# Unpacking the first expert layer's 4-bit weights inside the first mixing stage

### What is the reference?

```
ek = exp(min(f, 30)); ekv = ek * f
forward:  a = a * decay + ekv;  b = b * decay + ek      # nf, df
backward: the same from the end                        # nb, db
euk = exp(min(u + f, 30))
num = nf + nb - ekv + euk * f
den = df + db - ek + euk
h = sigmoid(x) * num / max(den, 1e-8) * (0.8 + 0.2 * tf)
```

```
codes = packed[..., :, None, :] >> (4 * arange(8)) & 15
weight = FP4_LUT[codes] * repeat(scales, 128)
# 16 experts and a shared one; gate_up 512 x 768, down 384 x 512 each
out = sum over the 4 chosen experts of w_e * swiglu(h @ gate_up[e]) @ down[e], plus the shared expert
```

### What does the change do?

`factors_stage` now comes first, and `open_stage` replaces the two unpackings and the mixing. Each of its 8 turns holds two tiles of the mixing and, for two experts, the unpacking of gate_up (at the head of the turn) and of down (after the floor of the first tile); the seventeenth expert is unpacked behind the last turn. Words, scales and outputs of the unpacking have one buffer each instead of two, and masks and codes share theirs between gate_up and down. The scales of two experts are one DMA instead of one for each group. Loads and stores of the unpacking are all issued by SyncE; the loads of f are now issued by GpSimd. The mixing drops four buffers: the exponentials, the inverse and its refinement work in place. In the diff, the removed body of `unpack_stage`, which is printed above, is cut.

```diff
--- before.py
+++ after.py
@@ -137,51 +137,117 @@
             dve.tensor_copy(grid(factor[:, :]), per_b(tfs))
 
 
-def mix_stage(nc, name, xT, x_in, hT, ident, f_dram, decay_of, bonus_of, factor_of):
-
-
+class Unpack:
+
+
+    def __init__(self, s, name, experts, words_dram, scales_dram, out_dram, mags, signs, mag_mask, sign_mask):
+        self.s, self.words_dram, self.scales_dram, self.out_dram = s, words_dram, scales_dram, out_dram
+        self.mags, self.signs, self.mag_mask, self.sign_mask = mags, signs, mag_mask, sign_mask
+        self.G, self.N = scales_dram.shape[0] // experts, words_dram.shape[1]
+        self.W = 16 * self.G
+        self.words, self.scales = s.sb(f"{name}_words", [P, self.N], INT32), s.sb(f"{name}_scales", [P, self.N])
+        self.out = s.sb(f"{name}_out", [P, 8, self.N])
+        self.loaded, self.stored, self.step, self.unpacked = (
+            s.sem(f"{name}_{n}") for n in ("loaded", "stored", "step", "unpacked"))
+
+    def load(self, sp, n, count=2):
+        rows, groups = count * self.W, count * self.G
+        sp.dma_start(self.words[0:rows, :], self.words_dram[bass.ds(n * 2 * self.W, rows), :]).then_inc(self.loaded, 16)
+        sp.dma_start(self.scales[0:rows, :],
+                     self.scales_dram[bass.ds(n * 2 * self.G, groups), :].unsqueeze(1).broadcast_to([groups, 16, self.N]))\
+          .then_inc(self.loaded, 16)
+
+    def unpack(self, dve, n, count=2):
+        rows, N, mag, sign = count * self.W, self.N, self.mags, self.signs
+        w = self.words[0:rows, :]
+        masked = lambda m: m[0:rows, :].broadcast_to([rows, N])
+        part = lambda m: m[0:rows, 0:N]
+        dve.wait_ge(self.loaded, 32 * n + 32)
+        dve.scalar_tensor_tensor(part(mag[0]), w, 2, masked(self.mag_mask), ALU.logical_shift_left, ALU.bitwise_and)
+        dve.scalar_tensor_tensor(part(sign[0]), w, 4, masked(self.sign_mask), ALU.logical_shift_left, ALU.bitwise_and)
+        dve.scalar_tensor_tensor(part(mag[1]), w, 2, masked(self.mag_mask), ALU.logical_shift_right, ALU.bitwise_and)
+        dve.tensor_tensor(part(sign[1]), w, masked(self.sign_mask), ALU.bitwise_and).then_inc(self.step, 1)
+        dve.wait_ge(self.step, 2 * n + 1)
+        for odd in range(2):
+            last = dve.tensor_tensor(part(mag[odd]), part(mag[odd]), part(sign[odd]), ALU.bitwise_or)
+        last.then_inc(self.step, 1)
+        self.s.apart(dve, self.step, 2 * n + 2)
+        if not isinstance(n, int) or n > 0:
+
+            self.s.apart(dve, self.stored, 16 * 2 * self.G * n)
+        for odd in range(2):
+            codes = part(mag[odd]).bitcast(FP8).rearrange("p (n b) -> p b n", b=4)
+            last = dve.scalar_tensor_tensor(self.out[0:rows, odd::2, :], codes, 64.0,
+                                            self.scales[0:rows, :].unsqueeze(1).broadcast_to([rows, 4, N]), ALU.mult, ALU.mult)
+        last.then_inc(self.unpacked, 1)
+
+    def store(self, sp, n, count=2):
+        for e in range(count):
+            dst = self.out_dram[bass.ds(2 * n + e, 1), :, :].rearrange("e (a r) (k n) -> k r (e a) n", r=16, k=self.G)
+            for k in range(self.G):
+                rows = slice(16 * (self.G * e + k), 16 * (self.G * e + k + 1))
+                sp.dma_start(dst[k], self.out[rows, :, :]).then_inc(self.stored, 16)
+
+
+def open_stage(nc, name, xT, x_in, hT, ident, f_dram, decay_of, bonus_of, factor_of, experts, packed):
+
+
+
+    PAIRS = experts // 2
     LAST = TILES // 2 - 1
     with Stage(nc, name) as s:
-        f, fm, um, ek, ekv, euk, euv, nf, nb, df, db, den, logs, tmp, rec, exact = (
-            s.sb(n, [P, 2, SEQ]) for n in ("f", "fm", "um", "ek", "ekv", "euk", "euv", "nf", "nb", "df", "db",
-                                           "den", "logs", "tmp", "rec", "exact"))
+        f, ek, ekv, euk, euv, nf, nb, df, db, den, tmp, rec = (
+            s.sb(n, [P, 2, SEQ]) for n in ("f", "ek", "ekv", "euk", "euv", "nf", "nb", "df", "db",
+                                           "den", "tmp", "rec"))
         ps_num, ps_den = ([s.ps(f"{n}{j}", [P, SEQ]) for j in range(2)] for n in ("ps_num", "ps_den"))
         f_in = [s.sem(f"f_in{j}") for j in range(2)]
         clipped, exps, products, sigmoids, scans = (s.sem(n) for n in ("clipped", "exps", "products", "sigmoids", "scans"))
         den_sums, num_sums, floored, inverted = (s.sem(n) for n in ("den_sums", "num_sums", "floored", "inverted"))
         tmp_done, h_done, refined = s.sem("tmp_done"), s.sem("h_done"), s.sem("refined")
+        mags, signs = ([s.sb(f"{n}{odd}", [P, 768], INT32) for odd in range(2)] for n in ("mag", "sign"))
+        mag_mask, sign_mask = s.sb("mag_mask", [P, 1], INT32), s.sb("sign_mask", [P, 1], INT32)
+        masks = s.sem("masks")
+        gate_up, down = (Unpack(s, n, experts, *part, mags, signs, mag_mask, sign_mask)
+                         for n, part in zip(("gate_up", "down"), packed))
         block = s.block()
 
         @block.sync
         def _(sp):
-            for j in range(2):
-                sp.dma_start(f[:, j, :], f_dram[:, j * SEQ:(j + 1) * SEQ]).then_inc(f_in[j], 16)
-            with sp.Fori(1, TILES // 2) as i:
-                for j in range(2):
-                    n = 2 * i + j
-
-                    sp.wait_ge(products, 2 * n - 2)
-                    sp.dma_start(f[:, j, :], f_dram[:, bass.ds(n * SEQ, SEQ)]).then_inc(f_in[j], 16)
+            gate_up.load(sp, 0)
+            down.load(sp, 0)
+
+            def turn(i, count):
+                for unit in (gate_up, down):
+                    sp.wait_ge(unit.unpacked, i + 1)
+                    unit.load(sp, i + 1, count)
+                    unit.store(sp, i)
+            turn(0, 2)
+            with sp.Fori(1, PAIRS - 1) as i:
+                turn(i, 2)
+            turn(PAIRS - 1, 1)
+            for unit in (gate_up, down):
+                sp.wait_ge(unit.unpacked, PAIRS + 1)
+                unit.store(sp, PAIRS, 1)
+            for unit in (gate_up, down):
+                sp.wait_ge(unit.stored, 16 * unit.G * experts)
 
         @block.scalar
         def _(act):
             def exponents(i, j):
                 n = 2 * i + j
                 act.wait_ge(clipped, 2 * n + 1)
-                after(act, products, 2 * n - 2)
-                act.activation(ek[:, j, :], fm[:, j, :], ACT.Exp).then_inc(exps, 1)
+                act.activation(ek[:, j, :], ek[:, j, :], ACT.Exp).then_inc(exps, 1)
                 act.wait_ge(clipped, 2 * n + 2)
-                after(act, den_sums, n - 1)
-                act.activation(euk[:, j, :], um[:, j, :], ACT.Exp).then_inc(exps, 1)
+                act.activation(euk[:, j, :], euk[:, j, :], ACT.Exp).then_inc(exps, 1)
 
             def invert(i, j):
                 n = 2 * i + j
                 act.wait_ge(floored, n + 1)
 
                 after(act, tmp_done, n - 1)
-                act.activation(logs[:, j, :], den[:, j, :], ACT.Ln).then_inc(inverted, 1)
+                act.activation(rec[:, j, :], den[:, j, :], ACT.Ln).then_inc(inverted, 1)
                 act.wait_ge(inverted, 2 * n + 1)
-                act.activation(rec[:, j, :], logs[:, j, :], ACT.Exp, scale=-1.0).then_inc(inverted, 1)
+                act.activation(rec[:, j, :], rec[:, j, :], ACT.Exp, scale=-1.0).then_inc(inverted, 1)
 
             act.preload_act_table_set(SIGMOID)
             act.wait_ge(x_in, 16)
@@ -219,15 +285,31 @@
                 after(pool, num_sums, n - 1)
                 pool.tensor_tensor(euv[:, j, :], euk[:, j, :], f[:, j, :], ALU.mult).then_inc(products, 1)
 
+            def load_f(i, j):
+                n = 2 * i + j
+
+                after(pool, products, 2 * n - 2)
+                pool.dma_start(f[:, j, :], f_dram[:, bass.ds(n * SEQ, SEQ)]).then_inc(f_in[j], 16)
+
+            load_f(0, 0)
+            load_f(0, 1)
             pool.wait_ge(sigmoids, TILES)
             make_products(0, 0)
+            load_f(1, 0)
             make_products(0, 1)
+            load_f(1, 1)
             make_h(0, 0)
-            with pool.Fori(1, LAST + 1) as i:
+            with pool.Fori(1, LAST) as i:
                 make_products(i, 0)
+                load_f(i + 1, 0)
                 make_h(i - 1, 1)
                 make_products(i, 1)
+                load_f(i + 1, 1)
                 make_h(i, 0)
+            make_products(LAST, 0)
+            make_h(LAST - 1, 1)
+            make_products(LAST, 1)
+            make_h(LAST, 0)
             make_h(LAST, 1)
 
         @block.tensor
@@ -254,10 +336,11 @@
         def _(dve):
             def clip(i, j):
                 n = 2 * i + j
+
                 dve.wait_ge(f_in[j], 16 * i + 16)
-                after(dve, exps, 2 * n - 2)
-                dve.tensor_scalar(fm[:, j, :], f[:, j, :], 30.0, None, ALU.min).then_inc(clipped, 1)
-                dve.tensor_scalar(um[:, j, :], f[:, j, :], bonus_of[:, bass.ds(n, 1)], 30.0, ALU.add, ALU.min)\
+                after(dve, den_sums, n - 1)
```

(38 more changed lines are left out.)

### What did one profiled run look like?

How to read it: one execution, slowest core, us unless ns; L and a number is a source line. 1 busy time by engine, 2 the same in 40 slices (tenths; PEclk the granted TensorE clock), 3 DMA queues, 4 the chain that set the end, 5 groups by cost and what they waited for, 6 DMA issues and landing times. The chain is left out here.

```text
span 3446.5 us, 46077 instructions
## 1 busy us (share of the span) xinstructions
PE 2182.8 (63%) x8935; PEld 1130.9 (33%) x8936; DVE 2084.6 (60%) x3308; ACT 1231.0 (36%) x2532; POOL 1607.5 (47%) x1810
## 2 busy tenths in 40 slices
PE   0004661299999999941411068888567767559996
PEld 0001231155555555520201034444233333323332
DVE  5667962188888888855675446556367777711111
ACT  0003210154444444410011057777666666411111
POOL 0003524565655665656057446666634544223332
PEclk9999875599999999975655589999788888779998
DMA  7972045557567665446733266656453222059996
GB/s 210 210 169 66 24 200 215 218 153 198 145 203 211 174 209 143 120 132 188 311 103 115 78 210 208 184 172 200 130 171 107 79 53 69 14 139 262 261 258 169
DMA packets 230746, 558.59 MB, mean 162 GB/s; under 512 B 75773, under 2 KB 100990, under 8 KB 223108
## 3 DMA queue, kind: packets, MB, share of 16 engines
q1 hardware_dynamic: 144868, 317.70, 29.3%
q0 software_dynamic: 61744, 187.20, 19.8%
q10 hardware_dynamic: 24048, 52.70, 6.4%
HBM read 636.95 MB, written 289.52 MB: 269 GB/s over the span
## 5 line engine op out<-in xcount | busy, mean ns | idle before, releaser
L1630 PE MATMUL tiles_ps_g<-tiles_wgu,tiles_xgT 128*128 (+1 forms) x2056 | 617.9, 437 | 29.3 <-issue 12.8
L1649 PE MATMUL tiles_ps_y<-tiles_wd,tiles_midT 128*128 (+2 forms) x1222 | 512.6, 537 | 0.5
L1630 PEld LDWEIGHTS tiles_ps_g<-tiles_wgu,tiles_xgT 128*128 128x128 f32 (+2 forms) x2056 | 282.3, 144 | 226.4 <-issue 105.6
L2049 POOL TENSOR_TENSOR all_hT<-all_hT 128x512 f32<-128x512 f32 x192 | 326.1, 1708 | 55.8 <-DVE all_hT L1974 48.3
L1598 POOL DMA_DIRECT2D l_y_rows<-tiles_y x289 | 162.3, 561 | 297.5 <-DVE tiles_y L1752 277.0
L833 POOL DMA_INDIRECT l_x_rows<-send_rows,send_picked x208 | 212.1, 1019 | 139.2 <-DVE send_picked L801 76.1
L1630 PE MATMUL tiles_ps_u<-tiles_wgu,tiles_xgT 128*128 x776 | 266.1, 486 | 0.0
L1015 POOL DMA_INDIRECT l_x_rows<-chain_rows,chain_picks x128 | 133.1, 1040 | 273.5 <-DVE chain_run L1377 239.4
L1693 ACT ACTIVATE tiles_sil<-tiles_ps_g 128x384 f32<-128x384 f32 (+1 forms) x161 | 68.4, 425 | 490.4 <-PE tiles_ps_u L1630 314.3
L1649 PEld LDWEIGHTS tiles_ps_y<-tiles_wd,tiles_midT 128*128 128x128 f32 (+2 forms) x1222 | 170.2, 150 | 161.9 <-issue 136.2
L1583 POOL DMA_INDIRECT out_rows<-tiles_y,tiles_ids x64 | 91.2, 1425 | 261.4 <-DMA out_rows<-tiles_y,tiles_ids 236.6
(11 more groups left out here) (327 smaller groups left out, 4828.1 us busy)
## 6 DMA issues: line engine op xcount, KB each, us to landing
tiles_wgu<-l_gate_up SPq DMA_DIRECT2D x97, 1536.0 KB
tiles_wd<-l_down SPq DMA_DIRECT2D x97, 768.0 KB
tiles_wgu<-l_gate_up_bf SPq DMA_DIRECT2D x192, 384.0 KB
l_x_rows<-route_zeros SPq DMA_DIRECT2D x24, 2048.0 KB, 29.6
tiles_wgu<-in_l_gate_up SPq DMA_DIRECT2D x64, 768.0 KB
tiles_wd<-l_down_bf SPq DMA_DIRECT2D x192, 192.0 KB
l_gate_up<-unpack_gate_up_out ACTq DMA_DIRECT2D x68, 384.0 KB
tiles_xg<-l_x_rows SPq DMA_DIRECT2D x97, 256.0 KB, 2.9
```

Of the source, the lines that this page charges most:

```text
L1630: last = pe.matmul(ps[b][:, 0:hi - lo], xgT[t.j][:, kt, :], home(wgu, at, kt)[:, lo:hi], start=kt == 0, stop=kt == CT - 1)
L1649: last = pe.matmul(ps_y[t.j % 2][:, :], midT[t.j][:, c, :], home(wd, at, c), start=c == 0, stop=c == IC - 1)
L2049: add = lambda a, b: pool.tensor_tensor(a, a, b, ALU.add).then_inc(self.sums, 1)
```

### How long did it take before?

| what | value |
| --- | --- |
| time before, median of 3 | 3448.34 us (3447.24 to 3449.78) |
| profiled execution | 3448.05 us, span 3446.5 us |
| VectorE busy over the span | 2084.6 us (60%) |
| TensorE busy over the span | 2182.8 us (63%) |
| DMA, mean over the span | 162 GB/s |

### Did it help?

New time over old: 0.9765, so faster.

| what | before | after |
| --- | --- | --- |
| time, median | 3449.06 us (3447.24 to 3453.35) | 3368.51 us (3365.8 to 3372.23) |
| ratio | | 0.9765, 95% interval 0.9749 to 0.9782 |
| profiled execution, span | 3446.5 us | 3370.7 us |
| the first expert layer's router begins at | 472.9 us | 394.5 us |
| VectorE busy over the span | 2084.6 us | 2085.0 us |

What follows compares the result with a forecast made beforehand. The prediction took VectorE to bound the joint stage: start 27, VectorE 355 and tail 8 us end at 390 against 472 us; less 6 us taken back, the gain is 76 us, giving 3372 us, range 3356 to 3394 us.

Steps and rivals of the forecast that it cites:

- VectorE bounds the joint stage: In the stage holding both unpacking and mixing, VectorE's unchanged work sets the length, about 355 us.
- DMA doesn't take over: In the joint stage DMA moves 58 MB over 355 us, 163 GB/s, under the 211 GB/s seen before.
- single buffers have time to be refilled: In the joint stage the unpacking's single buffers have most of a turn of 41.6 us to be refilled.
- The start: VectorE's start in the joint stage, behind the factors and the first load: about 27 us, an estimate.
- VectorE's part: VectorE's need in the joint stage: eight turns 333 us, seventeenth expert 20.4 us and the last ratio, about 355 us.
- a turn: One of eight rounds of the joint stage, two mixing tiles and two experts' unpackings: 41.6 us of VectorE.
- down's unpacking: VectorE's time for one unpacking of down, scaled by busy times from gate_up's 12.1 us: 8.3 us.
- The tail: Last stores and the barrier at the end of the joint stage: about 8 us.
- The end: End of the joint stage at 390 us, against 472 us before, 82 us less.
- The gain: Time saved by the whole kernel: 76 us, from 3448.3 to 3372 us.
- The charge for GpSimd: 6 us taken back in the joint stage for GpSimd's products meeting the unpacking on VectorE and for single buffers' waits.
- the 10.6 us that the prediction took for a tile: VectorE's time for one tile of the mixing, two of them 21.2 us in each turn.

### Why was the prediction right?

**The main cause.** The kernel went from 3449.1 to 3368.5 us because the joint stage, which unpacks the weights between the tiles of the mixing, filled most of the time in which VectorE had stood idle in the opening. Up to the first router the two kernels look like this (us, then busy of PE, PEld, DVE, ACT, POOL, PEclk, DMA share, GB/s), first before, then after:

```profile
4.00:472.00 468.00, 117.33 (x194) 40.93 (x194) 348.45 (x324) 52.81 (x87) 99.36 (x48) 0.95 0.52 124
```

```profile
4.00:394.00 390.00, 132.03 (x194) 45.45 (x194) 348.75 (x322) 52.71 (x87) 103.79 (x64) 0.73 0.62 149
```

VectorE's work is the same, 348.45 and 348.75 us. Its idle time falls from 119.6 to 41.3 us, by 78.3 us; the stretch gets shorter by 78 us. Shown by experiment: with the same work, single buffers and queue, but all unpacking ahead of the mixing, the kernel took 3426.7 us against 3452.4 us of the kernel before (timed anew, 10 executions), and the router began at 449.4 us instead of 394.5. So interleaving carries about 54.9 of the 78.4 us. The remaining 23.5 us come from the form of the code. One part is known: with the scales of two experts in one DMA, and nothing else changed in the kernel before, the router began 14.5 us earlier (3437.6 against 3452.4 us). The last 9 us weren't isolated. Candidates are the stage boundaries that have gone, at which VectorE stood idle: 17.7 us while gate_up's stores drained, 12.1 us for down's stores and the factors, and 8.1 us while ScalarE worked through the sigmoids ahead of the first exponential. Against them stands that the first unpacking now begins at 28.5 us and not at 18.4, behind the factors. The parts hang on the order in which they are taken: in the joint stage the merged loads are worth nothing (3369.3 us and the router at 393.8 us with one scale load for each group).

**That VectorE bounds the joint stage** held. It was busy for 347.1 of 360 us, and never waited for the unpacking's DMA behind the first load. With GpSimd's multiplications cut from 512 to 8 columns, which leaves out most of the products but keeps VectorE's program as it is, the stage ended 41.7 us earlier.

**That DMA doesn't take over** held. The prediction set 58 MB over 355 us, 163 GB/s, against 211 GB/s seen; the joint stage ran at 145 GB/s and a share of 0.62. It holds for one issuing queue too: with all unpacking ahead of the mixing, SyncE's queue alone carried 196 GB/s at a share of 0.85. The Trainium skill, page "DMA: Bandwidth & Descriptors", section "Issuing engines are not separate DMA queues", states that transfers from different issuing engines run on the same 16 DMA engines; the trace agrees, as one queue reached 196 GB/s, beside 211 and 167 GB/s in the two unpacking stages of before, whose loads and stores had a queue each.

**That single buffers have time to be refilled** held, and depends on the order. With the unpackings back to back the single output buffer of gate_up was waited for 8 times, 53.9 us in all; with some 30 us of other VectorE work between the unpackings of one kind it was never waited for.

**The terms of the sum.** The start was forecast at 27 us and was at 26.9; the factors waited 10.3 us for their loads, behind that of x, and VectorE then 6.8 us for the first load of f. VectorE's part was forecast at 355 us and took 360: a turn (two tiles of the mixing and two experts of each kind) lasted 42.3 us and not 41.6. About 0.3 us of that is down's unpacking, which the prediction had put at 8.3 us by scaling; undisturbed it took 8.6 us (67.66 to 76.30 us in the kernel with all unpacking first). The rest is about what GpSimd adds, see below. The tail was forecast at 8 us and took 7.4. The end was forecast at 390 us, or 396 with the 6 us for GpSimd and new waits, and was at 394.5. The gain was forecast at 76 us and was 80.6 in the medians, 75.8 between the two profiled spans. The profiled execution of the kernel after was the slowest of its four (3372.2 us), and the kernel before gave 3449.1 us once and 3452.4 us another time, so a few microseconds of the gain are not settled.

**The charge for GpSimd** came out small for a reason that the prediction didn't give. It put 6 us for products that now meet the unpacking and for waits that single buffers add. The waits didn't come, and most of the interference was there before and moved. Before, the backward scans took 2.15 and 2.22 us and the denominator's forward scan 1.61 us; undisturbed they take 1.20 and 1.22 us. That is 16 x (0.96 + 1.02 + 0.39) = 38 us in the mixing, and it stood in the 10.6 us that the prediction took for a tile. After, the denominator's scans run at 1.20 and 1.22 us, and the masks of the unpacking pay: the sign mask takes 1.88 us instead of 0.95 for gate_up and 1.62 instead of 0.68 for down. With the numerator's backward scan at 2.22 us as before, all excesses sum to about 41 us. The new part is some 3 us. The three scans before (count, busy us, mean ns of one, idle before):

```profile
L267 DVE TENSOR_TENSOR_SCAN mix_nb<-mix_ekv,all_decay 128x511 f32<-128x511 f32 x16 | 35.5, 2220 | 0.0
L267 DVE TENSOR_TENSOR_SCAN mix_db<-mix_ek,all_decay 128x511 f32<-128x511 f32 x16 | 34.4, 2151 | 0.0
L265 DVE TENSOR_TENSOR_SCAN mix_df<-all_decay,mix_ek 128x512 f32<-128x512 f32 x16 | 25.8, 1612 | 8.1 <-ACT mix_ek L172 8.1
```

One such exchange in the kernel after (start us, us, engine):

```profile
193.10 2.18 POOL L283 TENSOR_TENSOR open_ekv<-open_ek,open_f 128x512 f32<-128x512 f32 x1
194.72 1.37 DVE L166 SCALAR_TENSOR_TENSOR open_mag<-open_gate_up_words,open_mag_mask 128x768 int32<-128x768 int32 x1
195.24 1.98 POOL L286 TENSOR_TENSOR open_euv<-open_euk,open_f 128x512 f32<-128x512 f32 x1
196.02 2.01 DVE L167 SCALAR_TENSOR_TENSOR open_sign<-open_gate_up_words,open_sign_mask 128x768 int32<-128x768 int32 x1
197.96 0.95 DVE L168 SCALAR_TENSOR_TENSOR open_mag<-open_gate_up_words,open_mag_mask 128x768 int32<-128x768 int32 x1
```

VectorE's first mask ends at 196.09 us, 0.81 us behind the end of GpSimd's first product (195.28); its second ends at 198.03 us, 0.81 us behind the end of the next product (197.22). That is a little less than the 0.95 us of an undisturbed mask. Each engine seems to stand until the other's operation is over and then to run at its own speed, and the recorded durations seem to hold that wait: with no VectorE operation beside it, GpSimd's last multiplication of the mixing before took 1.26 us, where the two above took 2.18 and 1.98 us. The Trainium skill, page "SBUF — State Buffer", section "Who interferes with whom", states that a VectorE instruction with two SBUF inputs contends with a GpSimd instruction that reads SBUF, that the pair of ports the two share is an exclusive lock, and that the order of issue decides which of them blocks the other. The trace agrees: both masks end 0.81 us behind the end of a product. The size comes from the experiment: with the products cut, 41.7 us came back.

### What carries over to other kernels?

Look for neighbouring stages that don't depend on each other and have different limits (here DMA share 0.87 with VectorE at 64%, then VectorE at 93% with DMA share 0.07). The joint time here was the larger of the two sums of busy time, 347 us of VectorE work in 360, plus start and tail. Laying one unit of the one between units of the other also gave single buffers their refill time. A cheaper load in a stage bound by bytes mostly renames the wait (with the scales of two experts in one DMA in the kernel before, 62 us of waits for scales became 20, 31 us of waits for stores were new, 14.5 us were gained). Price interference of two engines by its sum before and after, not by the new encounters alone.

### What did the runs show of the hardware that was not expected?

GpSimd's multiplications cost the joint stage 41.7 us of 368 us, 11%, although GpSimd was busy for only 102 us there (one execution with the multiplications cut to 8 columns). A mask operation whose second operand is one column broadcast over the row, and a scan whose decay is broadcast in the same way, were both delayed beside GpSimd's multiplications (0.95 to 1.88 us, and 1.20 to 2.22 us).

TensorE's granted clock fell from 0.87 in the mixing before, where its work was 116.7 of 176 us, to 0.72 in the joint stage, where as many matmuls (192) lie in 360 us. Both are means of a clock that stood now at 2.4 GHz (1.00, as from 27 to 47 us of the joint stage) and now at 1.2 GHz (0.50, as from 367 to 387 us, where TensorE had no matmul). Their busy time rose from 116.7 to 131.4 us, and VectorE waited for none of them, so no cost of the lower clock shows in this stage.
